# Inverse norms of queries and keys by a power on GpSimd instead of a logarithm and an exponential on ScalarE

**Trace summary.** How to read it: one execution, slowest core, us unless ns; L and a number is a source line. 1 busy time by engine, 2 the same in 40 slices (tenths; PEclk the granted TensorE clock), 3 DMA queues, 4 the chain that set the end, 5 groups by cost and what they waited for, 6 DMA issues and landing times.

```text
span 499.9 us, 15228 instructions; the slowest of 8 cores (497.5 to 499.9 us)
## 1 busy us (share of the span) xinstructions
PE 442.6 (89%) x5826; PEld 366.8 (73%) x5826; DVE 437.7 (88%) x776; ACT 392.3 (78%) x834; POOL 328.6 (66%) x310
## 2 busy tenths in 40 slices
PE   0677899999999998989999899989999999899884
PEld 0455678878878877877778778778777778778763
DVE  2878899999999998998999888999999889999667
ACT  2579698798898788977977988867988967778683
POOL 3677769649669649767667696675696775475300
PEclk9899999999999999999999999999999999999996
DMA  7653100402300502200412110411210001211000
GB/s 199 217 187 91 29 17 23 167 22 67 86 18 19 170 22 66 86 19 17 152 42 64 52 54 18 149 33 45 81 46 27 22 23 45 85 46 33 3 3 21
DMA packets 15119, 32.06 MB, mean 64 GB/s; under 512 B 2172, under 2 KB 5832, under 8 KB 14408
## 3 DMA queue, kind: packets, MB, share of 16 engines
q1 hardware_dynamic: 15048, 31.09, 20.4%
HBM read 18.72 MB, written 0.56 MB: 39 GB/s over the span
## 4 chain that ended last, share of the span: by engine, by line
DVE 30%; PE 25%; issue 21%; ACT 19%; DMA 3%; SPq 1%; POOL 0%; DVEq 0%; ACTq 0%; POOLq 0%
DVE ssq L1079 8%; DVE pt L973 4%; ACT qT L714 4%; ACT sq L761 4%; PE ps L568 4%; PE ps L301 3%; DVE pr L991 3%; PE ps L289 3%; DVE fm L930 3%; DVE rprod L1055 3%; ACT kT L720 3%; PE ps L312 3%; DMA raw<-in_Wqkv 3%; PE ps L326 2%; PE ps L291 2%
## 5 line engine op out<-in xcount | busy, mean ns | idle before, releaser
L1055 DVE TENSOR_TENSOR rprod<-ps,tab 128x1024 f32<-128x1024 f32 x96 | 117.2, 1222 | 24.8 <-ACT sq L761 15.9
L1228 POOL TENSOR_TENSOR pr<-pr,rinv 128x512 f32<-128x512 f32 x48 | 50.2, 1045 | 116.5 <-DVE rinv L1005 116.5
L1198 POOL TENSOR_TENSOR qs<-rprod 128x512 f32<-128x512 f32 x96 | 121.3, 1285 | 1.7 <-DVE rprod L1055 1.7
L1214 POOL TENSOR_TENSOR qs<-qs,rr 128x512 f32<-128x512 f32 x96 | 99.8, 1050 | 20.5 <-ACT rr L704 20.5
L289 PE MATMUL ps<-wh,xl 128*128 128x512 f32 x144 | 63.5, 441 | 17.7 <-DVE cob L1130 4.6
L301 PE MATMUL ps<-con,qs 128*128 128x128 f32 x384 | 62.0, 285 | 0.8 <-ACT qT L714 0.8
L1079 DVE TENSOR_REDUCE ssq<-sq 128x16 f32<-128x1024 f32 x48 | 58.5, 1220 | 1.4
L312 PEld LDWEIGHTS ps<-kT,qT 128*64 128x64 f32 x1536 | 48.7, 138 | 13.6 <-issue 13.6
L291 PE MATMUL ps<-wh,xh 128*128 128x512 f32 x144 | 57.7, 401 | 0.0
L290 PE MATMUL ps<-wl,xh 128*128 128x512 f32 x144 | 57.6, 400 | 0.0
L714 ACT COPY qT<-ps 64x512 f32<-64x512 f32 x96 | 55.2, 575 | 1.1 <-PE ps L301 0.5
(11 more groups left out here) (133 smaller groups left out, 1007.0 us busy)
## 6 DMA issues: line engine op xcount, KB each, us to landing
vsh<-vnat SPq DMA_DIRECT2D x48, 192.0 KB, 2.4
raw<-in_Wqkv SPq DMA_DIRECT2D x5, 1536.0 KB, 7.2
wo<-in_Wo SPq DMA_DIRECT2D x6, 512.0 KB, 3.6
vsh<-vnat SPq DMA_DIRECT2D x36, 64.0 KB, 2.2
w<-in_W SPq DMA_DIRECT2D x6, 341.0 KB, 3.2
w<-in_W SPq DMA_DIRECT2D x6, 192.0 KB, 3.3
raw<-in_Wqkv SPq DMA_DIRECT2D x3, 256.0 KB, 5.8
raw<-in_Wqkv SPq DMA_DIRECT2D x1, 768.0 KB, 13.0
```

Source lines behind the costliest of these rows:

```text
L1055: return nc.vector.tensor_tensor(prod[:, :, j, :].rearrange("p c (h d) -> p c h d", d=DH), ps[:, bank, :].rearrange("p (h d) -> p h d", d= ...
L1198: nc.gpsimd.tensor_tensor(qs[:, u % 2, j].rearrange("p (h s d) -> p h s d", s=2, d=HALF), prod[:, 0, j].rearrange("p (h s d) -> p h s d", ...
L1214: nc.gpsimd.tensor_tensor(q3, q3, rr[:, 8 * j:8 * j + 8].unsqueeze(2).broadcast_to([P, 8, DH]), ALU.mult).then_inc(ts["normed"], 1)
```

**Starting point.**

| | before |
|---|---|
| time, median of 3 runs | 502.97 us (502.63 to 503.46) |
| span of the profiled execution, slowest core | 499.9 us |
| spans of the 8 cores in it | 497.5 to 499.9 us |
| granted TensorE clock, mean of a core | 0.984 to 0.993 |
| TensorE busy | 442.6 us (89%) |
| VectorE busy | 437.7 us (88%) |
| ScalarE busy | 392.3 us (78%) |
| GpSimd busy | 328.6 us (66%) |

**Task.**

```python
def l2norm(t):
    return t / jnp.maximum(jnp.linalg.norm(t, axis=-1, keepdims=True), 1e-12)

def attn_layer(x, Wqkv, qs, ksc, Wo):          # 16 heads of 64, window 32
    ...
    q = l2norm(q) * qs
    k = l2norm(k) * ksc
    ...
    q = q * cos * scale + rotate_half(q) * sin * scale
    k = k * cos * inv + rotate_half(k) * sin * inv
    out = local_attention(q, k, v)
    ...
```

**Modification.** ScalarE's logarithm and exponential of the 16 norms of a unit are dropped. GpSimd raises the bounded sum of squares to the power -0.5, element by element, with a tile that holds -0.5 everywhere; it stands in GpSimd's program behind the unit's rotary additions and before anything that reads the inverse norms. The factor of 256 leaves the rotary tables, and ScalarE's order is the same in all slots.

```diff
-    tables = np.stack([8 * RN * same(cos * scale), 8 * RN * to_other(sin * scale),
-                       RN * same(cos / scale), RN * to_other(sin / scale)], axis=1)
+    tables = np.stack([8.0 * same(cos * scale), 8.0 * to_other(sin * scale),
+                       same(cos / scale), to_other(sin / scale)], axis=1)
...
-    ssq, gs, rr = sb("ssq", [P, 16]), sb("gs", [P, 16]), sb("rr", [P, 16])
+    ssq, gs, rr, mh = (sb(n, [P, 16]) for n in ("ssq", "gs", "rr", "mh"))
...
-    def inverse_norms(act, u):
-        if has(u):
-            act.wait_ge(ts["squares_bounded"], u + 1)
-            nc.scalar.activation(gs[:], gs[:], ACT.Ln, scale=RN * RN).then_inc(ts["norms_log"], 1)
-            act.wait_ge(ts["norms_log"], u + 1)
-            after(act, "normed", 2 * u)
-            nc.scalar.activation(rr[:], gs[:], ACT.Exp, scale=-0.5).then_inc(ts["inverse_norms"], 1)
...
-            for step in ((exponentials_of, inverse_norms) if norm is not None else (inverse_norms, exponentials_of)):
-                if slot == 2 and step is exponentials_of:
-                    turned_copies(act, u)
-                step(act, u)
+            if slot == 2:
+                turned_copies(act, u)
+            exponentials_of(act, u)
...
         nc.gpsimd.memset(eps[:], EPS).then_inc(ts["eps_set"], 1)
+        nc.gpsimd.memset(mh[:], -0.5).then_inc(ts["exponent_set"], 1)
...
+            if has(u):
+                pool.wait_ge(ts["exponent_set"], 1)
+                pool.wait_ge(ts["squares_bounded"], u + 1)
+                after(pool, "normed", 2 * u)
+                nc.gpsimd.tensor_tensor(rr[:], gs[:], mh[:], ALU.pow).then_inc(ts["inverse_norms"], 1)
             early = 2 if u == 2 else u % 2
             if has(u):
                 for j in range(early):
                     normed(j)
```

More of the change, by code:

```diff
@@ L58 @@
 SLOTS = 2 * (NT - 1) + DOWN_SLOT + 2
-RN = 256.0
 BIAS_SLOT, GROUP_SLOT, GROUP_LAG = 4, 17, 10
@@ L158, in local_semaphores @@
     names = ("queries_projected keys_projected values_projected queries_rotated keys_rotated keys_squared "
-             "queries_squared values_copied squares_summed squares_bounded norms_log inverse_norms rotary_added "
+             "queries_squared values_copied squares_summed squares_bounded exponent_set inverse_norms rotary_added "
              "normed queries_turned keys_turned turned_queries_copied turned_keys_copied scores_ready maxima_ready "
```

**Estimate beforehand.** The prediction took VectorE, waiting for ScalarE's squares, as the pace: 4.2 to 7.6 us gained over 21 even slots, nothing in odd slots, GpSimd's power hidden. It forecast 497.5 us, range 493.5 to 502.5.

**After the run.** Run time went up by 7.9%.

The changed kernel takes 542.13 us (median of 4 runs, 541.52 to 543.50) against 502.80 us for the kernel before (4 runs). The ratio is 1.0785, 95% interval 1.0758 to 1.0811: 39 us slower.

What follows compares the result with a forecast made beforehand.

Steps and rivals of the forecast that it cites:

- A power will cost more: On GpSimd: a plain 16-column operation was estimated at about 0.43 us; a power was to take longer, by an unstated amount.
- up to 1.4 us is hidden: On GpSimd: a power of up to about 1.4 us per unit was to fit into waits and idle time, costing nothing.
- the slack: GpSimd's spare time: 3.99 us idle in the even slot; 0.61 us wait and 0.88 us idle in the odd slot.
- the line drawn from 256 and 512 columns: GpSimd's plain operation: from 0.73 us at 256 columns and 1.04 at 512, about 0.43 us estimated for 16 columns.
- at 3 us each about 515 us: GpSimd becomes the limit: each pair grows 0.5 us, 12 us over 24 pairs; chance of any slower result 0.20.
- The copies start 0.36 us earlier, 4.2 to 7.6 us together: ScalarE's copies of turned queries and keys, then squares, start earlier; 0.2 to 0.36 us gained in each of 21 even slots.

**Why the prediction was wrong.**

**The main cause.** The kernel became 39 us slower because the power of 128x16 occupies GpSimd for 2.92 us, 48 times. With a product of 0.23 us at the same place the kernel took 501.1 us. With the power added to the unchanged kernel, its output read by nobody, it took 538.3 us, against 502.1 for the kernel before on that chip. The rest of the change, measured with the product in the power's place, makes no difference that is clear of the noise (501.1 against 502.1 us).

**"A power will cost more" than 0.43 us, and up to 1.4 us is hidden.** This is the step that failed. The forecast put GpSimd's side at nothing: no row had the power's price, and the forecast took it to lie under the slack that it had read in GpSimd's program. It was 2.92 us, twice the slack. From 1.66 us for 8 columns and 2.92 for 16 an estimate is 0.158 us per column and 0.39 us for the rest. The plain product of 16 columns took 0.23 us, so even the line drawn from 256 and 512 columns (0.43) was too high.

**The slack itself was read nearly right.** With the power on 8 of the 16 columns (1.66 us) the kernel took 506.5 us, 5.4 more than with the product.

**The rival "at 3 us each about 515 us" was the right mechanism with a wrong size.** It set the power's time against all of GpSimd's idle time in a pair of slots, 5.48 us. (Each slot takes one of the 48 units of work; feed-forward steps stand in every second one, and the even and the odd slot make a pair.) Two series of GpSimd's work do not have that time.

The first runs from the even slot into the odd one: power, softmax weights, normalised queries and keys, table, rotary additions. It can start only when VectorE has bounded the sums of squares from below (the bound), at 224.10 us in the kernel before, and the weights could start at 226.36, so of the 3.99 us of idle time only 2.3 us can take a power. In the changed kernel GpSimd does this series without a pause (246.70 to 255.78 us), and VectorE's next bound ends with it: in the middle of the kernel the stretch from the even slot's bound to the odd one's takes 9.24 us instead of 8.58. Over the kernel these stretches grew by 23.6 us.

The second is in the odd slot: power, normalised queries, remainder of the weights, softmax weights, and TensorE behind them. In one odd slot of the changed kernel VectorE had the inverse sums at 134.4 us, GpSimd reached the weights at 137.1, and TensorE stood for 1.87 us. Over the kernel TensorE's wait for these weights rose from 2.1 to 28.8 us. The stretches from the odd slot's bound to the next even one's grew by 13.2 us. TensorE's granted clock fell besides (0.72 in one window of 4 us, 1.00 throughout the matching pair before), and its busy time rose by 13 us with the same matmuls; whether its waits brought that about was not tried apart.

**"The copies start 0.36 us earlier, 4.2 to 7.6 us together".** The first half holds: VectorE's wait for the squares fell from 0.53 to 0.18 us. The sum does not: with the product in the power's place the ratio to the kernel before was 0.9988 (0.9958 to 1.0017). The chain was followed only to the next instructions. A few further on stands the bound of the sums, a tensor_scalar on SBUF of 128x16, which ends when GpSimd's rotary additions end: at 232.68 against 232.64 before, at 233.50 against 233.47 with the product. It grew from 0.31 to 0.66 us and took back what was gained. In the last three pairs of both traces, where it is not held, the gain stays (8.08 to 8.16 us from the even slot's bound to the odd one's, against 8.42 to 8.45). The row was in the trace before the change: the same instruction takes 0.16 us in the even slots, where GpSimd is idle.

The Trainium skill, page "SBUF — State Buffer", section "Who interferes with whom", states that VectorE in a 2-port mode, which tensor_scalar can enter, contends with GpSimd, and that whichever issued first has the ports for its whole instruction while the other is blocked. It states too that a VectorE instruction with two SBUF inputs contends with a GpSimd instruction that reads SBUF, and that tensor_reduce never contends on trn2. The traces agree: in the changed kernel the bound took 0.64 us on the mean as a tensor_scalar and 0.18 us written as a tensor_reduce, and the remainder of the tokens, a subtraction with both operands in SBUF, took 0.28 to 1.43 us. One bound of 1.85 us (231.94 to 233.79) was held even over the start of a second GpSimd addition, as one addition takes 1.28 us.

That freeing VectorE of this wait brings out ScalarE's gain was shown in part. With the bound as a reduction and the remainder moved behind the subtraction of the maxima, 13 of the 24 stretches from the even slot's bound to the odd one's took 8.08 to 8.10 us without ScalarE's operations and 8.43 to 8.48 with them. The whole kernel was not faster without them (ratios to the kernel before 0.9943 against 0.9881), as time was lost elsewhere; the moved remainder, now held by GpSimd more often, took 16.5 us against 7.7. These two edits by themselves, with ScalarE's operations kept, made the kernel before about 4 us faster (499.3 against 503.3, medians at full clock). What the drop of the clock cost by itself was not tried.

**What to carry to other kernels.**

An operation with no row in any trace has no place inside a slack: measure its length first, or give the case in which it is longer the larger chance. Count slack along the series that ends at the waiting engine, from the moment at which the added work has its input, and not as the idle time of an engine over a period: of 3.99 us idle only 2.3 us could take the power. And before time won on one engine is summed up, follow it to the next instruction that GpSimd holds on VectorE: where that one ends with GpSimd's work, the gain stops there.

**What the runs showed of the hardware.**

- GpSimd's power took 1.65 us for 128x8 and 2.91 us for 128x16 of float32, the product 0.22 us for 128x16 (medians of 48 each).
- A shift of 0.14 us between VectorE and GpSimd decided about a microsecond. At 194 to 204 us of the kernel before, VectorE's product of two SBUF tiles started at 200.05, 0.08 us ahead of a GpSimd instruction, and took 0.28 us. In the kernel with the product in place of the power it came 0.06 us after GpSimd's and took 1.09; from the odd slot's bound to the next even one's were 11.08 us there and 10.01 before, and two more slots show the same (11.08 against 10.00 and 10.02). The kernel before, VectorE and then GpSimd:

```profile
200.05 0.28 DVE L930 TENSOR_TENSOR fm<-fc,fr 128x128 f32<-128x128 f32 x1
...
200.13 1.07 POOL L1239 TENSOR_TENSOR probs<-probs,rc 128x384 f32<-128x384 f32 x1
```

The kernel with the product, GpSimd and then VectorE:

```profile
200.05 1.00 POOL L1232 TENSOR_TENSOR probs<-probs,rc 128x384 f32<-128x384 f32 x1
...
200.11 1.09 DVE L917 TENSOR_TENSOR fm<-fc,fr 128x128 f32<-128x128 f32 x1
```
